# Reciprocals in the head's own step, the first norm's statistics in step 8, and query and key tails in pairs

### What is the reference?

```python
h = h + attention(layernorm(h))
h = h + ffn(layernorm(h))

# attention, per sequence and head
q, k, v = split(x @ W_qkv + b_qkv)        # 8 heads of 165 x 192
attn = softmax(q @ k.T) / sqrt(192)
out = concat_heads(attn @ v) @ W_proj + b_proj
# ffn: logits = x @ gate_w.T; two best experts per token; position of the
# token in its expert's list by a running count; expert network on the rows
```

### Which lines change?

- VectorE takes the reciprocals of head s in step s, behind the correction of the turned probabilities of head s - 2. Before, it took those of head s - 1 in step s, ahead of that correction.
- The statistics of the first norm for sequence i + 2 move from step 4 to step 8.
- The choice of experts is spread over steps 7 to 9 in place of 7 to 10, and the counts stand ahead of all query chunks.
- The seventh value product moves from step 10 to the place between the queries and the keys.
- The third column block of a chunk now holds tails so that one copy over two neighbouring banks handles two heads of a pair of chunks. The even chunk's bank is released with the odd one's, and ScalarE waits for a count from VectorE before the tails.
- In the last projection of a turn, the scores of the next turn's first head come after 28 passes in place of 26.

```diff
-                uses += [v[s - 4]] if s >= 4 and leads else []
-            uses += q[0:1] if leads else []
-            uses += routing[2:] if follows else []
-            uses += q[1:] + k + v[7:] if leads else []
+                uses += [v[s - 4]] if 4 <= s < 10 and leads else []
+            return uses + (routing[2:] if follows else []) + q + v[6:7] + k + v[7:] + y[1:]
...
+        def tail_banks(part, kind, n):
+            begin = {"before": 0, "first": uses.size("before")}.get(part, uses.size("before") + uses.size("first"))
+            first = (begin + uses.lists[part].index((kind, n - 1))) % GB
+            assert first + 1 < GB
+            return ring_banks[:, first:first + 2, 2 * SP:2 * SP + S].rearrange("p k s -> p s k")
...
             def qk_high(i, part, kind, n):
...
-                nc.scalar.copy(pairs[:, :, 2 * n:2 * n + 2], src[:, 0:2, 0:S].rearrange("p k s -> p s k"))
-                nc.scalar.copy(r[0:64, 2 * n, :], src[0:64, 2, 0:S])
-                nc.scalar.copy(r[0:64, 2 * n + 1, :], src[64:128, 2, 0:S]).then_inc(ring_act, 1)
+                last = nc.scalar.copy(by_token(main)[:, :, 2 * n:2 * n + 2], src[:, 0:S, :])
+                if n % 2:
+                    a.wait_ge(main_low, (0 if part == "before" else i * 4 + 4) + 2 * (kind == "k") + n // 2 + 1)
+                    ends = tail_banks(part, kind, n)
+                    for half in range(2):
+                        js = slice(2 * (n - 1) + 2 * half, 2 * (n - 1) + 2 * half + 2)
+                        last = nc.scalar.copy(by_token(pair)[0:64, :, js], ends[64 * half:64 * half + 64])
+                last.then_inc(ring_act, 1)
...
             def qk_low(i, part, kind, n):
...
+                if n % 2 == 0:
+                    last.then_inc(main_low, 1)
+                else:
+                    ends = tail_banks(part, kind, n)
+                    for half in range(2):
+                        js = slice(2 * (n - 1) + 2 * half, 2 * (n - 1) + 2 * half + 2)
+                        dst = by_token(q_l1)[0:64, :, js] if kind == "q" else by_token(pair)[64:128, :, js]
+                        last = nc.vector.tensor_tensor(dst, ends[64 * half:64 * half + 64], by_token(pair)[0:64, :, js].bitcast(F32), ALU.subtract)
+                    last.then_inc(ring_dve, 2)
...
                     if s < HEADS:
                         maxes(i, s)
-                    if s <= HEADS:
-                        invs(i, s - 1)
+                    if s == 2:
+                        invs(i, 1)
                     if s == 2 and leads:
                         xt_low(i, part)
                     if s < HEADS + 2:
                         probs_t_l(i, s - 2)
+                    if s < HEADS:
+                        invs(i, s)
...
                         if s == 7:
                             choose_likelihood(i - 1)
+                            choose_most(0)
                         if s == 8:
-                            choose_most(0)
                             choose_first(0)
+                            choose_most(1)
                         if s == 9:
-                            choose_most(1)
-                        if s == 10:
                             choose_first(1)
                             choose_weights()
...
-                    if s == 4 and two_follow:
+                    if s == 8 and two_follow:
                         ln1_stat(i + 2)
...
-                    passes(dst[0:m, 0:D], pairs[:26], stop=False)
+                    passes(dst[0:m, 0:D], pairs[:28], stop=False)
...
-                if leads:
-                    qk(i, part, "q", 0)
                 if follows:
                     counting(part, i, i - 1)
...
-                for n in range(1, 4):
+                for n in range(4):
                     qk(i, part, "q", n)
+                v_product(i, part, 6)
                 for n in range(4):
                     qk(i, part, "k", n)
```

More of the change, by code:

```diff
@@ L79, in turn @@
                 uses += y[0:1] if s == 9 else []
-                uses += [v[s - 4]] if s >= 4 and leads else []
-            uses += q[0:1] if leads else []
-            uses += routing[2:] if follows else []
-            uses += q[1:] + k + v[7:] if leads else []
-            return uses + y[1:]
+                uses += [v[s - 4]] if 4 <= s < 10 and leads else []
+            if not leads:
+                return uses + routing[2:] + y[1:]
+            return uses + (routing[2:] if follows else []) + q + v[6:7] + k + v[7:] + y[1:]
         self.lists = {
-            "before": xt + v[:4] + q + k + v[4:],
+            "before": xt + v[:4] + q + v[4:5] + k + v[5:],
             "first": turn(False, True),
@@ L159, in sem @@
             return persistent.enter_context(nc.semaphore(name))
-        bank = [persistent.enter_context(nc.psum_tensor(f"bank{n}", [128, 512], F32)) for n in range(8)]
-        ring = bank[:GB]
+        ring_banks = persistent.enter_context(nc.psum_tensor("ring_banks", [128, GB, 512], F32))
+        ring = [ring_banks[:, n, :] for n in range(GB)]
+        bank = ring + [persistent.enter_context(nc.psum_tensor(f"bank{n}", [128, 512], F32)) for n in range(GB, 8)]
         score_bank = bank[5:7]
@@ L336, in build @@
         q_doubled = sem("q_doubled")
+        main_low = sem("main_low")
         o_doubled = [sem(f"o_doubled{t}") for t in range(2)]
@@ L415, in pieces @@
             both = lambda t: t.rearrange("p n (k d) -> p n k d", k=2)
-            return [(both(dst[:, :, 0:256]), src[:, :, :, 0:128]), (both(dst[:, :, 256:]), src[:, :, :, 128:D])]
+            four = lambda t: t.rearrange("p (g b) c -> p g b c", b=2)
+            tails_ = src.rearrange("p n k d -> p (n k) d").rearrange("p (g h b) d -> p g h b d", h=2, b=2)
+            return [(both(dst[:, :, 0:256]), src[:, :, :, 0:128])] + [
+                (four(dst)[:, :, b, 256:].rearrange("p g (h d) -> p g h d", h=2), tails_[:, :, :, b, 128:D]) for b in range(2)]
         def runs_of(g):
@@ L525, in _ @@
             sp.dma_start(bias_raw[0:paired, 0:256].rearrange("n (k d) -> n k d", k=2), pairs[:, :, 0:128]).then_inc(bias_loaded, 16)
-            sp.dma_start(bias_raw[0:paired, 256:].rearrange("n (k d) -> n k d", k=2), pairs[:, :, 128:D]).then_inc(bias_loaded, 16)
+            for b in range(2):
+                ends = b_qkv[0:2 * W].rearrange("(g h b d) -> g h b d", h=2, b=2, d=D)[:, :, b, 128:D]
+                sp.dma_start(bias_raw[b:paired:2, 256:].rearrange("n (h d) -> n h d", h=2), ends).then_inc(bias_loaded, 16)
             sp.dma_start(bias_raw[paired:, :], b_qkv[2 * W:3 * W].rearrange("(n c) -> n c", c=2 * D)).then_inc(bias_loaded, 16)
@@ L629, in turn @@
                 load_v(i + 1, 0)
-                store_v(part, i, 5, 6)
+                store_v(part, i, 5)
                 double_o(i, part, 1)
                 double_q(i, part)
-                store_v(part, i, 7)
+                store_v(part, i, 6, 7)
             sp.wait_ge(stage1_done, 4)
@@ L937, in _ @@
                 if r == 0:
-                    a.wait_ge(bias_loaded, 16 * 3)
+                    a.wait_ge(bias_loaded, 16 * 4)
                     nc.scalar.copy(bias_h[:], bias_raw[:]).then_inc(bias_high, 1)
@@ L957, in qk_high @@
                 src = use(part, i, (kind, n))
-                src = src[:, 0:3 * SP].rearrange("p (k s) -> p k s", k=3)
+                src = src[:, 0:2 * SP].rearrange("p (k s) -> p s k", k=2)
                 main, pair = (q_h[:, 0, :], q_h[:, 1, :]) if kind == "q" else (k_h, k_hl)
-                r = pair[:, 0:ROWS].rearrange("p (s j) -> p j s", j=HEADS)
-                pairs = main[:, 0:ROWS].rearrange("p (s j) -> p s j", j=HEADS)
-                nc.scalar.copy(pairs[:, :, 2 * n:2 * n + 2], src[:, 0:2, 0:S].rearrange("p k s -> p s k"))
-                nc.scalar.copy(r[0:64, 2 * n, :], src[0:64, 2, 0:S])
-                nc.scalar.copy(r[0:64, 2 * n + 1, :], src[64:128, 2, 0:S]).then_inc(ring_act, 1)
+                by_token = lambda t: t[:, 0:ROWS].rearrange("p (s j) -> p s j", j=HEADS)
+                last = nc.scalar.copy(by_token(main)[:, :, 2 * n:2 * n + 2], src[:, 0:S, :])
[6 more added lines that the diff above has]
+                last.then_inc(ring_act, 1)
             def xt_high(i, part, b):
@@ L1042, in turn @@
                         zt_evac(part, i, i - 1)
-                    if s >= 4 and leads:
+                    if 4 <= s < 10 and leads:
                         v_evac(i, part, i + 1, s - 4)
                 if leads:
-                    for kind in "qk":
-                        for n in range(4):
-                            qk_high(i, part, kind, n)
+                    for n in range(4):
+                        qk_high(i, part, "q", n)
+                    v_evac(i, part, i + 1, 6)
+                    for n in range(4):
+                        qk_high(i, part, "k", n)
                     v_evac(i, part, i + 1, 7)
@@ L1055, in _ @@
                 v_evac(0, "before", 0, n)
[L1056 to L1059, removed]
```

(32 more changed lines are left out.)

### What did one profiled run look like?

The page is one execution under the profiler, slowest core; times in us unless marked ns, Lnnn a source line. Parts: engine busy times, 40 slices in busy tenths (PEclk is TensorE's granted clock), DMA queues, the critical chain, the costliest instruction groups (busy, mean ns, idle before and its releaser), DMA issues.

```text
span 2285.7 us, 59387 instructions
## 1 busy us (share of the span) xinstructions
PE 2046.9 (90%) x17550; PEld 1925.1 (84%) x17550; DVE 1579.5 (69%) x5773; ACT 1193.0 (52%) x3994; POOL 1209.4 (53%) x2823
## 2 busy tenths in 40 slices
PE   3478999999999999999999999999999399999997
PEld 3368888898888889988888888898888399999997
DVE  3444777777777777777777777777777366766774
ACT  2343555555555555555555555555555145555553
POOL 0122556565665566565656565565665325555554
PEclk9687999999999999999999999999999699999999
DMA  9476444434444444444444444344444224444432
GB/s 197 84 211 183 114 114 118 127 103 110 112 129 110 113 114 129 110 109 110 116 124 108 109 121 129 104 110 111 118 119 124 45 50 74 73 78 80 79 57 26
DMA packets 306911, 248.89 MB, mean 109 GB/s; under 512 B 87010, under 2 KB 299585, under 8 KB 306801
## 3 DMA queue, kind: packets, MB, share of 16 engines
q1 hardware_dynamic: 249788, 217.03, 36.4%
q0 software_dynamic: 41984, 19.26, 6.3%
q10 hardware_dynamic: 15093, 12.03, 1.9%
HBM read 121.13 MB, written 108.18 MB: 100 GB/s over the span
## 4 chain that ended last, share of the span: by engine, by line
POOL 37%; issue 30%; PE 21%; DVE 5%; DMA 3%; POOLq 2%; ACT 2%; SPq 0%; DVEq 0%; ACTq 0%
PE bank L1607 19%; POOL slot_rows L783 8%; POOL probs_n L807 8%; POOL probs_n L806 5%; POOL tick L685 2%; POOL rs L727 2%; DMA bias_raw<-in_L_attn_b_qkv 1%; POOL x_norm L745 1%; POOL h_res L789 1%; POOL out_rows L888 1%; PE bank L1905 1%; POOL x_norm L746 1%; POOL rms L753 1%; POOLq L479 1%; DMA img<-in_x 1%
## 5 line engine op out<-in xcount | busy, mean ns | idle before, releaser
L806 POOL TENSOR_TENSOR probs_n<-probs,row_inv 83x128 f32<-83x128 f32 x512 | 203.4, 397 | 409.8 <-DVE row_inv L1336 408.6
L994 ACT ACTIVATE probs<-bank,neg_max 83x165 f32<-83x165 f32 x512 | 197.5, 390 | 209.1 <-DVE neg_max L1331 206.3
L1772 PE MATMUL bank<-ident,probs_n 83*128 83x83 f32 x1024 | 165.8, 261 | 104.5 <-POOL probs_n L807 65.5
L888 POOL DMA_INDIRECT out_rows<-y_out,token_i x128 | 206.3, 1612 | 87.0 <-issue 75.0
L1772 PEld LDWEIGHTS bank<-ident,probs_n 83*128 83x128 f32 x1024 | 105.3, 147 | 162.8 <-POOL probs_n L807 137.0
L783 POOL DMA_INDIRECT slot_rows<-z_row,slot_i x128 | 220.4, 1722 | 40.3 <-issue 37.3
L1607 PE MATMUL bank<-xt_h,wq_h 128*128 128x166 f32 x768 | 213.6, 278 | 1.9 <-DVE o_l L1352 1.9
L1607 PE MATMUL bank<-xt_l,wq_hb 128*128 128x166 f32 x768 | 213.6, 278 | 0.0
L1607 PE MATMUL bank<-xt_h,wq_l 128*128 128x166 f32 x768 | 213.5, 278 | 0.0
L1607 PE MATMUL bank<-xt_h,wq_hl 128*128 128x166 f32 x768 | 213.3, 278 | 0.0
L1607 PE MATMUL bank<-xt_l,wq_h 128*128 128x166 f32 x768 | 212.1, 276 | 0.0
(11 more groups left out here) (257 smaller groups left out, 8204.5 us busy)
## 6 DMA issues: line engine op xcount, KB each, us to landing
v_rows<-v_out SPq DMA_DIRECT2D x128, 288.0 KB, 2.6
v_rows<-v_out SPq DMA_DIRECT2D x128, 240.0 KB, 2.8
v_h<-v_rows SPq DMA_DIRECT2D x64, 384.0 KB
v_l<-v_rows SPq DMA_DIRECT2D x64, 384.0 KB
v_rest<-v_rows SPq DMA_DIRECT2D x192, 126.0 KB
q_h<-q_h SPq DMA_DIRECT2D x32, 330.0 KB, 3.5
slot_rows<-empty_row ACTq DMA_DIRECT2D x8, 1313.0 KB
zs_in<-slot_rows SPq DMA_DIRECT2D x32, 328.2 KB
```

Of the source, the lines that this page charges most:

```text
L806: nc.gpsimd.tensor_tensor(probs_n[:, g % 2, t, 0:KEYS], main, inv.to_broadcast([T0, KEYS]), ALU.mult)
L888: pool.indirect_dma_start(out=out, out_offset=bass.IndirectOffsetOnAxis(ap=token_i[:, c, t:t + 1], axis=0), in_=y_out[:, c % 2, t, :], in_ ...
L994: nc.scalar.activation(probs[:, g % 3, t, 0:S], src[:, t, 0:S], ACT.Exp, bias=neg_max[:, g, t:t + 1], accum_out=row_sum[:, g, t:t + 1]).th ...
L1772: last = nc.tensor.transpose(probs_t_bank[:, part * SP + t * T0:part * SP + (t + 1) * T0], probs_n[:, g % 2, t, part * KEYS:(part + 1) * K ...
```

### How fast was the old version?

| what | value |
|---|---|
| time, median of 3 runs (range) | 2283.24 us (2282.29 to 2285.08) |
| the profiled execution: time, span | 2287.52 us, 2285.7 us |
| PE (TensorE matmul) busy | 2046.9 us, 90% |
| DVE (VectorE) busy | 1579.5 us, 69% |
| ACT (ScalarE) busy | 1193.0 us, 52% |
| POOL (GpSimd) busy | 1209.4 us, 53% |
| mean granted clock of TensorE | 0.949 |

### What did the forecast say?

The prediction took PE to set the pace in the attention turns. Of 2.6 us a turn of waits it took 1.3 as won, about 40 us over 31 turns, giving 2243 us, from 2218 to 2269.

### What happened to the run time?

The kernel now needs 3.1% less time.

| what | before | after |
|---|---|---|
| time, median of 4 runs (range) | 2282.76 us (2279.5 to 2285.08) | 2213.24 us (2209.77 to 2215.01) |
| ratio, 95% interval | | 0.9691 (0.9674 to 0.9708) |
| span of the profiled execution | 2285.7 us | 2211.3 us |
| mean granted clock | 0.949 | 0.968 |

The change makes the kernel 69.5 us faster, 3.1%. The range of the prediction, 2218 to 2269 us, began above that.

The account below looks back on a forecast made before the run.

Parts of the forecast that it names:

- the late reciprocals of the middle heads: Heads 4 to 7: with reciprocals in the head's own step, GpSimd can normalise several us earlier; about 40 us won.
- the 0.82 us wait: VectorE, head 4's turn: the first norm's statistics wait 0.82 us for a DMA, ahead of the next head's maxima and the reciprocals.
- 2.6 us a turn of named waits: PE before the turns of the probabilities: 2.1 us for GpSimd, 0.5 for VectorE's correction; 1.3 us a turn taken as won.
- the idle time that the prediction counted: PE in the attention turns, 655 to 1740 us: busy 1,025.94 of 1,085.00 us, so at most 59 us idle, 5.4%.
- stays or grows: Some of PE's wait for VectorE stays or grows as routing steps move forward; no separate size given.
- The early heads stay bound by GpSimd: The early heads stay bound by GpSimd itself, whose norm scaling sits between heads 2 and 3; no size given.
- The paired tails: They halve narrow copies on ScalarE and VectorE; ScalarE waits for PE there (66.9 us before 104 query copies), so PE gains nothing.
- The danger named: Paired bank release and ScalarE's wait for VectorE stall PE: 0.5 us at each pair, 62 us, about 2305 us; slower 0.08.

### Why was the prediction right in direction and too small in size?

The prediction said that the late reciprocals of the middle heads hold GpSimd and so PE, and that moving them wins 40 us. Faster was right. The time came out 69.5 us faster.

**The main cause** is the place of the first norm's statistics, in step 4. They stood on VectorE ahead of the next head's maxima, of the reciprocals and of the correction of the turned probabilities, and waited there for a DMA. With them alone moved to step 8 the kernel took 2229.56 us, 54 us less than before. The prediction saw the 0.82 us wait, but gave the win to the reciprocals. With the reciprocals alone moved, the kernel took 2256.62 us, 27 us less: PE then waited less for GpSimd (15.7 us in 1,200 us, 48.9 before) but more for VectorE's correction, which stood behind the same statistics (57.7 us, 11.2 before). Both together took 2193.04 us: the reciprocals add 36.5 us once the statistics are out of their way.

**The step that failed** is the size of the win: the prediction read 2.6 us a turn of named waits and took 1.3 us of them as won, 40 us over 31 turns. A turn became shorter by 2.4 us, from 51.25 to 48.84 us on average, while PE's named waits stayed as they were (60.1 us before and 59.4 us after in 1,200 us). The yardstick was wrong, in two ways:

- A wait cost more than its named idle time. At head 4, in the turn around 690 us before and 669 us after, PE lost 1.0 us (1.33 us from the scores to the values before, 0.33 us after), of which 0.35 us is named; most of the rest is shown as busy. So the idle time that the prediction counted (at most 59 us in 1,085) is not where the win came from: between 655 and 1600 us it was 51.5 us before and 49.4 us after.
- The clock. The stretch of the profile that gave 5.4% idle also gave 0.97 as the granted clock, and the prediction passed over it. Between 230 and 1610 us the trace of before has 18 stretches at half clock, 71.7 us in all. Each starts behind the waits at heads 3 and 4; in 16 of them the gate's small products had begun, in two they followed 0.4 and 0.7 us later. In the trace of the whole change there is none in the same stretch, nor with the statistics alone moved. With the reciprocals alone moved there were 10. With the input of that norm loaded earlier, so that the statistics stayed in step 4 but no longer waited for it (2261.88 us), there were 11; there a turn with such a fall took 50.8 us on average and one without it 49.9 us. At that price the 18 falls are worth about 16 us, an estimate. The Trainium skill, "TensorE: Matmul & The Clock Gate", Part 1, says that half speed is the resting state and that activity lifts it. Of this the traces show the two rates, 1.0 and 0.5 alone, and not what sets off a fall.

**The part that got no price** works the other way. The choice of the first expert's largest likelihood, 0.6 us on VectorE, moved from step 8 to step 7, and there it stands ahead of the correction of head 6, for which PE waits at head 7. With this piece alone put back the kernel took 2190.28 us, 23 us less than the whole change. The prediction said that some of VectorE's wait "stays or grows" as routing steps move forward. It did grow (11.2 us before, 27.3 us with the statistics and the reciprocals alone, 43.0 us with the whole change, in 1,200 us), but the sum held no term for it.

In sum, each on top of the one before: the wait for the DMA is worth 24 us, the place of the statistics 30 more, the reciprocals 36.5, and about 20 go back with the routing piece (the whole change against its two main parts alone). That leaves about 70.

**What held.** The early heads stay bound by GpSimd: about 16 us of waiting for it in 1,200 us remained. The paired tails win nothing: without them, all else of the change kept, the time was 2209.75 us (2213.24 with them), though pairing saves 61 us of VectorE in 945. The danger named, a stall of PE at the four pairs of a turn (62 us), did not come.

**What stays open.** With the earlier load the waits at heads 3 and 4 were alike in turns with a fall and without, so they are not enough to say when the clock falls. No run held the clock fixed, so its share was not measured apart from the waits. Turns without a fall give an estimate: they took 49.9 us with the earlier load and 49.1 us with the statistics moved, so the place of the statistics cost 0.8 us a turn, about 25 us over 31 turns, with the clock full in both. With the falls it was 30.

### What carries over to other kernels?

On an engine that works its list in order, look for what stands ahead of the piece that the bottleneck waits for: work that nobody needs soon, and above all work that waits for a DMA, belongs behind it, and a small routing piece ahead of it can cost its full length every turn (0.6 us of work, 0.7 us of waiting here). Measure a wait from start to start across it, and not by its named idle time, and read the granted clock in the same row. When a change has several parts, one that moves the wanted work earlier may show its worth only when the part that clears the way is there too.

### What was not expected of the hardware?

The clock fell to half in a turn in which PE was busy for 48.5 of 50.9 us and waited for no more than 0.5 us at a time. It fell behind the waits at heads 3 and 4, near the gate's products with 8 columns, and with the earlier load it cost 0.6 to 1.0 us each time. Between 230 and 1610 us it did not fall in any of the five kernels with the statistics in step 8, though in the whole change PE still waited for up to 1.3 us at head 7.
